# Turning the row maxima of attention by fp32r matmuls with a rounded identity, in a graph attention layer on eight cores

### What is the reference?

```python
q, k, v = heads(x @ wq + bq), heads(x @ wk + bk), heads(x @ wv + bv)     # 8 heads of 48
scores = einsum('bhqd,bhkd->bhqk', q, k) * 48 ** -0.5 + adj[:, None]
ctx = einsum('bhij,bhjd->bhid', softmax(scores), v)                      # softmax over k
h = rmsnorm(x + ctx @ wo + bo, alpha1, gamma1)
y = rmsnorm(h + silu(h @ w1 + b1) @ w2 + b2, alpha2, gamma2)             # d_ff = 1536
out = layernorm(x + y)                                                   # all fp32
```

### What was edited?

`neg_max` becomes an fp32r tile, so VectorE writes its maxima rounded to fp32r. A second identity, `ident_r`, is made by one more ScalarE copy of 128 x 128 near the start, and TensorE waits for it once, before the first C. The four transposes of each C become four fp32r matmuls of the same shape: the 128 x 65 slice of `neg_max` is the stationary operand, the 128 columns of `ident_r` move. The zeroing of `neg_max` and the warm-up matmuls read or write the same bytes as fp32.

```diff
-        ident = sb("ident", [P, P])
+        ident, ident_r = sb("ident", [P, P]), sb("ident_r", [P, P], F32R)
...
-        neg_max = sb("neg_max", [P, 2, QT, HALF + 1])
+        neg_max = sb("neg_max", [P, 2, QT, HALF + 1], F32R)
...
+        ident_rounded = sem("ident_rounded")
...
-            pool.memset(neg_max[:], 0.0).then_inc(zeroed, 1)
+            pool.memset(neg_max[:].bitcast(F32), 0.0).then_inc(zeroed, 1)
...
             split_hi(1)
             act.wait_ge(bias_ready, 2)
+            act.wait_ge(ident_ready, 1)
+            act.activation(ident_r[:], ident[:], ACT.Copy).then_inc(ident_rounded, 1)
...
-            zeros = neg_max[:].rearrange("p g t r -> p (g t r)")[:, 0:P]
+            zeros = neg_max[:].bitcast(F32).rearrange("p g t r -> p (g t r)")[:, 0:P]
...
                 elif kind == "C":
 
+                    if (b, i) == (0, 0):
+                        pe.wait_ge(ident_rounded, 1)
                     pe.wait_ge(scores_read, 2 * (AT_UNIT["M", b, i, QT - 1] + 1))
                     for qt in range(QT):
-                        last = pe.transpose(bank[0:HALF + 1, qt * P:(qt + 1) * P], neg_max[:, group(b, i) % 2, qt, :], ident[:])
+                        last = pe.matmul(bank[0:HALF + 1, qt * P:(qt + 1) * P], neg_max[:, group(b, i) % 2, qt, :], ident_r[:], start=True, stop=True)
                     last.then_inc(max_done, 1)
```

### Where does the old version spend its time?

The page is one execution under the profiler, slowest core; times in us unless marked ns, Lnnn a source line. Parts: engine busy times, 40 slices in busy tenths (PEclk is TensorE's granted clock), DMA queues, the critical chain, the costliest instruction groups (busy, mean ns, idle before and its releaser), DMA issues.

```text
span 262.3 us, 3670 instructions; the slowest of 8 cores (260.8 to 262.3 us)
## 1 busy us (share of the span) xinstructions
PE 243.9 (93%) x1283; PEld 182.5 (70%) x1283; DVE 193.2 (74%) x409; ACT 120.0 (46%) x231; POOL 84.1 (32%) x100
## 2 busy tenths in 40 slices
PE   5597999999999999999879999999999999999990
PEld 5474774555666546556534678899999888899990
DVE  4839787967779778998989399977437678537555
ACT  4252475745575365745777855533001144331111
POOL 8601119410100104145654095005753330057000
PEclk9999999999999999999999999999999999999997
DMA  5999401600322302621030532520400004000100
GB/s 147 257 239 270 105 10 27 143 0 19 99 47 69 124 0 73 157 70 60 2 119 9 176 94 91 130 78 0 147 36 30 30 34 150 0 0 2 60 30 30
DMA packets 14246, 20.76 MB, mean 79 GB/s; under 512 B 1442, under 2 KB 10148, under 8 KB 14228
## 3 DMA queue, kind: packets, MB, share of 16 engines
q1 hardware_dynamic: 13600, 18.36, 24.5%
q0 software_dynamic: 624, 2.17, 3.3%
q10 hardware_dynamic: 4, 0.00, 0.0%
HBM read 17.38 MB, written 1.57 MB: 72 GB/s over the span
## 4 chain that ended last, share of the span: by engine, by line
PE 80%; DVE 13%; ACT 3%; issue 2%; DMA 1%; ACTq 0%; DVEq 0%
PE fill_ps L926 25%; PE score_ps L926 13%; PE fill_ps L1081 12%; PE score_ps L1015 11%; PE ctx_ps L1029 8%; PE ctx_ps L1081 7%; DVE score_ps L785 3%; DVE probs L795 2%; PE fill_ps L985 1%; DVE alpha_b L725 1%; PE fill_ps L978 1%; DMA ctx_raw<-in_L_gnn_bq_dram 1%; DVE actl L830 1%; DVE wkl L734 1%; DVE bias_b L725 1%
## 5 line engine op out<-in xcount | busy, mean ns | idle before, releaser
L785 DVE CUSTOM_DVE_ANT_0 score_ps<-score_ps,adj_q 128x512 f32<-128x512 f32 x64 | 42.9, 711 | 18.3 <-PE score_ps L1015 18.3
L653 ACT ACTIVATE probs<-probs 128x512 f32<-128x512 f32 x64 | 38.3, 628 | 34.6 <-DVE probs L795 34.4
L795 DVE TENSOR_TENSOR probs<-score_ps,adj_k 128x512 f32<-128x512 f32 x64 | 41.0, 681 | 1.8 <-PE score_ps L1015 1.8
L474 POOL TENSOR_TENSOR values<-values,gamma_b 128x384 f32<-128x384 f32 x8 | 8.2, 1019 | 75.4 <-ACT values L620 65.1
L1029 PE MATMUL ctx_ps<-probs,values 128*64 128x512 f32 x128 | 31.1, 606 | 0.0
L1015 PE MATMUL score_ps<-q_parts,k_parts 49*128 49x512 f32 x192 | 28.5, 401 | 2.4 <-ACT q_parts L631 1.0
L1015 PEld LDWEIGHTS score_ps<-q_parts,k_parts 49*128 49x128 f32 x192 | 16.8, 185 | 8.8 <-DVE probs L795 4.6
L1081 PE MATMUL fill_ps<-w2h,acth 128*128 128x384 f32 x60 | 20.1, 335 | 0.0
L1081 PE MATMUL fill_ps<-w2h,actl 128*128 128x384 f32 x60 | 20.1, 334 | 0.0
L1081 PE MATMUL fill_ps<-w2l,acth 128*128 128x384 f32 x60 | 20.0, 334 | 0.0
L830 DVE TENSOR_TENSOR actl<-act_f,acth 128x512 fp32r<-128x512 f32 x24 | 18.8, 785 | 0.8
(11 more groups left out here) (168 smaller groups left out, 545.5 us busy)
## 6 DMA issues: line engine op xcount, KB each, us to landing
raw_ff<-in_L_gnn_w_dram SPq DMA_DIRECT2D x12, 384.0 KB, 3.2
adj_q<-in_adj_dram SPq DMA_DIRECT2D x8, 256.0 KB, 6.0
adj_k<-in_adjT_dram SPq DMA_DIRECT2D x8, 256.0 KB, 8.1
x_in<-in_xT_dram SPq DMA_DIRECT2D x6, 256.0 KB, 7.5
x_res<-in_x_dram POOLq DMA_DIRECT2D x2, 768.0 KB, 7.4
x_res<-in_x_dram SPq DMA_DIRECT2D x2, 768.0 KB, 4.8
out_dram<-h_rows SPq DMA_DIRECT2D x8, 192.0 KB, 1.9
k_parts<-k_parts SPq DMA_DIRECT2D x10, 60.0 KB
```

The costliest lines, as they stand in the source:

```text
L653: act.activation(probs[:, slot, h, :], probs[:, slot, h, :], ACT.Exp).then_inc(exp_done, 1)
L785: dve.tensor_tensor_reduce(out=score_ps[u % 2][h][:], in0=score_ps[u % 2][h][:], in1=adj_q[:, i, :], scale=-1.0, scalar=BIG, op0=ALU.add, ...
L795: dve.tensor_tensor(probs[:, x_no % PROB_SLOTS, h, :], score_ps[u % 2][h][:], adj_k[:, i, :], ALU.add)\
```

### How long did it take before?

| | before |
|---|---|
| median of 3 runs | 264.55 us (264.5 to 264.64) |
| profiled execution | 264.12 us, span of its slowest core 262.3 us |
| spans of the eight cores | 260.8 to 262.3 us |
| TensorE matmul (PE) busy | 243.9 us, 93% |
| TensorE weight load (PEld) busy | 182.5 us, 70% |
| VectorE (DVE) busy | 193.2 us, 74% |
| ScalarE (ACT) busy | 120.0 us, 46% |
| GpSimd (POOL) busy | 84.1 us, 32% |

### What did the forecast say?

The prediction took TensorE to bound attention. To 264.55 us it added 3 us for dearer matmuls in the eight turnings of maxima, and nothing for ScalarE's copy or VectorE: 267.5 us, range 263.3 to 268.6 us.

### Faster or slower?

Run time stayed within half a per cent, down by 0.24%.

The kernel after takes 263.74 us against 264.56 us (medians of 22 executions each). The ratio is 0.9976 with an interval of 0.9965 to 0.9986: faster by a quarter of a per cent, 0.4 to 0.9 us. Some executions, one of 292.08 us of the kernel before among them, fell in a slower state: every ratio, and every median of the experiments, leaves them out. The forecast was 267.5 us and slower.

The account below looks back on a forecast made before the run.

Parts of the forecast that it names:

- What bounds the kernel there: In attention, TensorE is busy 93% of the span, so its time for turning maxima reaches the end nearly whole, eight times.
- The price of the narrow fp32r matmul: In each turning of maxima: 0.065 us per 128-column matmul at the wide fp32r rate, or, held likelier, 0.23 us as plain fp32.
- the forecast of 3 us: Over the eight turnings: of 4.2 us lost on TensorE, some falls into its own waits, and 3 us is counted.
- TensorE's part: At the plain fp32 price, each turning of maxima loses 0.52 us on TensorE, 4.2 us in eight.
- The other side of the forecast: Narrow fp32r matmuls run at the wide rate; each turning gains 0.15 us, kernel 263.4 us; chance 0.28 of over 0.2% faster.
- The parts set at nothing: ScalarE's extra copy at the start, 0.2 us, falls into a wait; VectorE writes as many elements as before, nothing counted.

### Why was the prediction wrong?

**The main cause.** The change makes the kernel faster because four fp32r matmuls of 128 moving columns hold TensorE for 0.24 to 0.30 us, where four fp32 transposes of the same shape held it for 0.40 to 0.49 us. Over the eight times that maxima are turned into rows, TensorE's time falls from 3.61 to 2.31 us. With the fp32 transposes put back and everything else of the change kept, the kernel took 1.0008 times the time before (0.9993 to 1.0024), so the swap is all of it, as far as that interval can tell.

**What bounds the kernel there: right in the main.** The prediction said that TensorE sets the pace of attention, that its time reaches the end nearly whole, and that the latency of the turning delays the exponentials besides. With each of the narrow fp32r matmuls done three times, TensorE's time for the turning grew by 3.86 us and the stretch from the first to the last turning by 3.37 us. With as many more of them put outside the turning, so that ScalarE still got its rows early, the stretch up to the start of the last turning was the same within 0.1 us (105.5 and 105.6 us). So up to there it is TensorE's time that counts, and earlier rows bring nothing.

**The price of the narrow fp32r matmul: wrong, and the step that turned the forecast round.** The prediction had two prices, one scaled from fp32r matmuls of 512 columns (0.065 us), one from plain fp32 context matmuls (0.23 us), and held the second likelier for a narrow matmul, because no row showed a narrow one in fp32r. The gap in the rows was the only reason given, and it speaks for neither price. Measured, an additional fp32r matmul of 128 columns costs 0.060 us, so the fp32r rate holds down to 128 columns. So the step that failed is the price of the new matmuls: the sum added 3 us for them, and they took 1.30 us off TensorE. Plain fp32 matmuls in the same place cost 0.21 to 0.23 us each and made the kernel 1.0121 times as slow (1.0091 to 1.0151), 3.2 us: the forecast of 3 us fits that kernel, and not this one. Even there the prediction had TensorE's part too high, 4.2 us where it was 3.50 us, and it called plain fp32 four times the price of fp32r where its own 0.93 and 0.26 us make 3.6. The Trainium skill, in FP8 and Floating Point Precision, TensorE Precision Notes, says that true fp32 is made in four passes through the array; the measured 0.22 against 0.060 us agrees roughly. The Trainium skill, in TensorE: Matmul & The Clock Gate, "Wait — 56ns, not 53.3ns?", gives 55.6 ns from start to start for warm matmuls of 128 columns back to back; the 0.060 us measured here for fp32r is near it.

**The other side of the forecast: right in its mechanism and in TensorE's gain, too high in what reaches the end.** It said that at the wide rate each turning gains 0.15 us, 1.2 us in all, and that the kernel takes 263.4 us. TensorE's gain is 0.16 us on average, 1.30 us in all, but the kernel gains only 0.4 to 0.9 us and takes 263.74 us.

**What of the gain was lost: not foreseen on this side.** The prediction let all of the 1.2 us through. In the trace, TensorE is done 0.19 us sooner with the second turning and then stands 0.20 us waiting for VectorE; behind the sixth its wait for VectorE grows from 0.26 to 0.46 us; and behind the last turning its wait for ScalarE's copies grows from 1.00 to 1.18 us. There ScalarE begins its copies only when its exponentials are done, so faster matmuls do not bring them forward. That leaves about 0.9 us by the traces (119.1 us before and 118.3 us after, from the first turning to the last context matmul), and 0.4 to 0.9 us by the times.

**The parts set at nothing: right.** VectorE's write of a maximum takes 141 ns in either format, and the additional copy of the identity (0.29 us, estimated at 0.2) ends 2.6 us before ScalarE's next work can begin.

### What carries over to other kernels?

A turn of fp32 data that may be rounded to fp32r is cheaper in fp32r, by a matmul with a rounded identity or by a transpose, which cost the same here: the data's format made the difference. Where no row has the shape that a change introduces, scale from rows of the same format before going to another format, and read what TensorE is held for from the starts of neighbouring rows, not from the duration of one. A saving on the bounding engine is to be followed to the next wait of that engine each time it occurs: of eight here, three were eaten by a wait for another engine.

### What did the runs show of the hardware?

- For 65 stationary and 128 moving columns, four in a row: plain fp32 matmuls 0.84 to 0.93 us, fp32 transposes 0.40 to 0.49 us, fp32r matmuls and fp32r transposes 0.24 to 0.30 us. An fp32 transpose is thus at neither the rate of plain fp32 nor that of fp32r.
- The duration of one record (273 ns for the fp32 transpose, 225 ns for the fp32r matmul) is more than twice what the instruction holds TensorE for (0.10 to 0.12 us, and 0.060 to 0.075 us). The Trainium skill, in TensorE: Matmul & The Clock Gate, Part 4: PE-mode transpose, gives about 275 ns for a transpose of 128x128 bf16 in one kernel's context; the 273 ns here, for 128x65 fp32, is near it, yet four of them hold the engine for only 0.40 to 0.49 us.
- With two narrow matmuls added behind a wait of 1.2 us (and behind seven other turnings), the granted clock fell to 1.2 GHz for a few microseconds on six of eight cores, which cost 1.4 us on average. With eight added it did not fall, and the cause stays open. So a change of a tenth of a microsecond around such a wait brought more than it was worth by itself.
